# Prologue and attention ends of a two-layer gated cross-attention kernel reordered, with idle matmuls, and layer 0's exponentials all taken by head on ScalarE

**Profile.** The page is one execution under the profiler, slowest core; times in us unless marked ns, Lnnn a source line. Parts: engine busy times, 40 slices in busy tenths (PEclk is TensorE's granted clock), DMA queues, the critical chain, the costliest instruction groups (busy, mean ns, idle before and its releaser), DMA issues.

```text
span 523.4 us, 11050 instructions
## 1 busy us (share of the span) xinstructions
PE 484.4 (93%) x3381; PEld 433.9 (83%) x3382; DVE 294.6 (56%) x685; ACT 223.7 (43%) x613; POOL 207.6 (40%) x304
## 2 busy tenths in 40 slices
PE   2699999999989989999999999999789999999995
PEld 1578888888778889999999999998679898989884
DVE  0477988888852463422212222121599998998754
ACT  1148778677651113122221222210367665666631
POOL 4468778778620042222222222211242343432222
PEclk9999999999995699999999999999999999999999
DMA  7999704108051165665565655631400000000001
GB/s 187 272 322 311 239 10 154 49 10 262 20 193 37 56 211 195 208 190 178 205 214 207 200 171 200 217 106 39 160 2 2 11 10 20 11 20 21 11 22 40
DMA packets 50810, 65.35 MB, mean 125 GB/s; under 512 B 4926, under 2 KB 42298, under 8 KB 50778
## 3 DMA queue, kind: packets, MB, share of 16 engines
q1 hardware_dynamic: 44954, 56.09, 34.2%
q0 software_dynamic: 2416, 6.43, 3.5%
q10 hardware_dynamic: 3408, 2.44, 1.4%
HBM read 57.73 MB, written 7.21 MB: 124 GB/s over the span
## 4 chain that ended last, share of the span: by engine, by line
PE 76%; DVE 9%; issue 6%; ACT 3%; SPq 2%; DMA 2%; POOL 1%; DVEq 0%; ACTq 0%; POOLq 0%
PE o_ps L708 15%; PE o_ps L526 11%; PE score_ps L697 8%; PE pt_ps L697 8%; PE pt_ps L510 6%; PE in_ps L487 6%; PE out_ps L606 5%; PE score_ps L568 4%; PE out_ps L541 2%; PE out_ps L591 2%; DVE mx_sb L1185 2%; PE score_ps L564 2%; DVE s_sb L1194 1%; DMA gb<-n_L_ffn_expert_bias_dram 1%; PE in_ps L683 1%
## 5 line engine op out<-in xcount | busy, mean ns | idle before, releaser
L708 PE MATMUL o_ps<-wide,hT 128*128 x368 | 83.3, 379 | 0.7 <-DVE ys_sb L1363 0.7
L526 PEld LDWEIGHTS o_ps<-vblk,pt_sb 124*128 124x128 f32 x640 | 79.6, 194 | 4.6 <-ACT pt_sb L741 3.2
L526 PE MATMUL o_ps<-vblk,pt_sb 124*128 124x51 f32 x640 | 79.4, 271 | 1.8 <-ACT pt_sb L741 1.7
L708 PEld LDWEIGHTS o_ps<-wide,hT 128*128 128x128 f32 x368 | 68.1, 190 | 9.4 <-issue 1.1
L741 ACT ACTIVATE pt_sb<-pt_ps 124x640 f32<-124x640 f32 x64 | 44.9, 701 | 36.5 <-PE pt_ps L510 36.1
L899 POOL DMA_INDIRECT expert_y<-ys_sb,row_u x23 | 23.3, 1012 | 82.2 <-DVE ys_sb L1363 82.2
L907 POOL TENSOR_TENSOR po_ve<-po_mv,power 128x1 f32<-128x1 f32 x32 | 7.1, 221 | 108.0 <-DVE po_mv L1254 108.0
L510 PE MATMUL pt_ps<-cst,s_sb 128*124 128x128 f32 x320 | 46.8, 278 | 0.5 <-ACT pt_sb L741 0.3
L941 POOL TENSOR_TENSOR wide<-wide,rt_sb 128x616 f32<-128x616 f32 (+1 forms) x32 | 44.7, 1399 | 3.1 <-DMA wide<-in_fside_Bx16xSxS_dram 3.1
L697 PEld LDWEIGHTS score_ps<-xnT_sb,w_sb 128*128 128x128 f32 x384 | 44.7, 192 | 1.4 <-ACT xnT_sb L741 0.8
L697 PE MATMUL score_ps<-xnT_sb,w_sb 128*128 128x128 f32 x384 | 44.9, 275 | 0.6 <-ACT xnT_sb L741 0.6
(11 more groups left out here) (174 smaller groups left out, 856.7 us busy)
## 6 DMA issues: line engine op xcount, KB each, us to landing
w_sb<-in_L_ffn_w_dram SPq DMA_DIRECT2D x23, 1024.0 KB, 4.8
wide<-in_fside_Bx16xSxS_dram SPq DMA_DIRECT2D x8, 1232.0 KB, 12.0
wide<-in_L_ffn_w_dram SPq DMA_DIRECT2D x8, 1024.0 KB, 7.0
w_sb<-expert_y SPq DMA_DIRECT2D x8, 256.0 KB, 4.5
out_dram<-x_sb SPq DMA_DIRECT2D x16, 128.0 KB, 1.9
b2t_sb<-in_L_ffn_b_dram SPq DMA_DIRECT2D x12, 128.0 KB, 2.9
b2s_sb<-in_L_ffn_b_dram SPq DMA_DIRECT2D x11, 128.0 KB, 2.9
x_sb<-in_x_dram SPq DMA_DIRECT2D x4, 256.0 KB, 9.0
```

The costliest lines, as they stand in the source:

```text
L526: t = nc.tensor.matmul(o_ps[:, b, at:at + WH * HV], pt_sb[0:TW, kv % 2, w * P:(w + 1) * P], vblk[0:TW, b, w, c, :, :].rearrange("p h e -> ...
L708: i = nc.tensor.matmul(o_ps[:, 0, 0:D], hT_sb[parity][:, f, :], w2_sb[:, bass.ds(e * (FC * D) + f * D, D)], start=(f == 0), stop=(f == FC ...
```

**Starting point.**

| what | before |
|---|---|
| time, median of 3 runs | 522.25 us |
| profiled execution, its time | 525.29 us |
| its span | 523.4 us |
| TensorE busy | 484.4 us (93%) |
| ScalarE busy | 223.7 us (43%) |
| GpSimd busy | 207.6 us (40%) |
| 50 to 90 us (layer 0's pipeline): TensorE, VectorE, ScalarE, GpSimd busy of 40 | 39.78, 34.05, 30.67, 31.91 us |
| 130 to 160 us: granted TensorE clock | 0.91 |
| 160 to 170 us (end of layer 0's attention): granted clock | 0.50 |
| 170 to 180 us: granted clock | 0.58 |
| 505 to 523 us (end of layer 1's attention): granted clock | 1.00 |

**Computes.**

```python
x = x + tanh(g_xattn[0]) * L0_xattn(layernorm(x), ctx, ctx, bias[B,16,1024,77], mask)   # bias + causal + padding, softmax
x = x + tanh(g_ffn[0])   * L0_ffn(layernorm(x))       # top-1 of 8 experts: relu(x w1[e] + b1[e]) w2[e] + b2[e]
x = x + tanh(g_xattn[1]) * L1_xattn(layernorm(x), ctx, ctx)                             # no bias, no mask
x = x + tanh(g_ffn[1])   * (real(ifft(fft(layernorm(x)) @ (wr + i*wi))) + bias)
```

**Change tried.** In layer 0 ScalarE exponentiates all eight heads one by one, with the maximum as bias operand, and GpSimd's subtraction and its semaphore are gone. In the prologue the first half of the first bias pair is loaded ahead of the small loads and of two weight matrices; TensorE waits for the small loads only after the first tile's queries and the second tile's transpose; the context and keys get buffers of their own (the context) or borrow another (the keys); weight transposes, value preparation and row preparation move one step later; 28 matmuls on zeros stand ahead of everything, and 3 and 5 idle ones beside the key projection. In the draining steps of both layers idle matmuls are placed differently. In the routing, one of two GpSimd multiplications goes to VectorE. GpSimd adds the output bias row later.

```diff
@@ sync: loads
             load_x(0, 0, 2)
-            load_raw(2)
-            load_raw(3)
+            load_bias(0, (0,))
             ... (four small loads)
-            load_bias(0)
+            load_raw(2)
+            load_raw(3)
+            load_bias(0, (1,))
@@ tensor: attend
                 transpose_x(1, 1)
                 if l == 0:
+                    pe.wait_ge(small_in, 16 * 4)
+                    ... (the four small transposes, moved here)
                     pe.wait_ge(s["kbd_ready"], QH)
@@ tensor: step
-                    late = isinstance(j, int) and 4 * j + k > UNITS + LAG_V
+                    late = isinstance(j, int) and 4 * j + k > UNITS
-                    if l == 0 and isinstance(j, int) and 4 * j + k == 0:
+                    if l == 0 and isinstance(j, int) and 4 * j + k == 1:
                         turn_weights(2, 4)
                     if tail:
+                        if 4 * j + k in (UNITS + 1, UNITS + 2):
+                            keep_warm(score_ps[:, 0, :], 3)
                         weigh(j, k)
-                            if late:
-                                keep_warm(score_ps[:, 0, :], 4)
+                            if isinstance(j, int) and 4 * j + k == UNITS + 4:
+                                keep_warm(score_ps[:, 0, :], 2)
                         post(j, k, tail)
+                        if isinstance(j, int) and 4 * j + k in (UNITS + 4, UNITS + 6):
+                            keep_warm(score_ps[:, 0, :], (4 * j + k - UNITS) // 2 - 1)
-                            if late:
+                            if isinstance(j, int) and 4 * j + k in (UNITS + 3, UNITS + 5, UNITS + 7):
                                 keep_warm(score_ps[:, 0, :], 3)
@@ tensor: prologue
+            def keep_warm_blank(n):
+                for i in range(n):
+                    nc.tensor.matmul(score_ps[:, 0, 0:P], on_sb[:, 0, 0:P], on_sb[:, 0, P:2 * P], start=True, stop=True)
+            pe.wait_ge(warm_ready, 1)
+            keep_warm_blank(28)
             pe.wait_ge(cst_in, 16)
             turn_weights(0, 2)
             turn_context(0)
+            keep_warm(o_ps[:, 0, :], 3)
             project_keys(0)
-            pe.wait_ge(small_in, 16 * 4)
-            ... (the four small transposes)
+            keep_warm(o_ps[:, 0, :], 5)
             attend(0)
-            keep_warm(score_ps[:, 0, :], 8)
+            keep_warm(score_ps[:, 0, :], 6)
@@ scalar: step
-                        for h in range(QH if l == 0 else UH, UH):
-                            v = s_sb[:, kk, h * KEYS:(h + 1) * KEYS]
-                            nc.scalar.activation(v, v, ACT.Exp, bias=mx_sb[:, kk, h:h + 1])
                         if l == 0:
-                            act.wait_ge(subbed, 4 * j + k)
-                        n = QK if l == 0 else UK
-                        nc.scalar.activation(s_sb[:, kk, 0:n], s_sb[:, kk, 0:n], ACT.Exp).then_inc(s["exp_done"], 1)
+                            for h in range(UH):
+                                v = s_sb[:, kk, h * KEYS:(h + 1) * KEYS]
+                                i = nc.scalar.activation(v, v, ACT.Exp, bias=mx_sb[:, kk, h:h + 1])
+                        else:
+                            i = nc.scalar.activation(s_sb[:, kk, 0:UK], s_sb[:, kk, 0:UK], ACT.Exp)
+                        i.then_inc(s["exp_done"], 1)
@@ gpsimd: step
-                    if l == 0 and unit_on(j, k):
-                        pool.wait_ge(s["maxed"], 4 * j + k + 1)
-                        v = s_sb[:, k, 0:QK].rearrange("p (h k) -> p h k", h=QH)
-                        nc.gpsimd.tensor_tensor(v, v, mx_sb[:, k, 0:QH].unsqueeze(2).to_broadcast([P, QH, KEYS]),
-                                                ALU.add).then_inc(subbed, 1)
@@ routing: gpsimd, then vector
-            nc.gpsimd.tensor_scalar(hi_hot[:, :, 1, :], one, cst[:, C_TOKEN:C_TOKEN + 1], None, ALU.mult
-                                    ).then_inc(high_made, 1)
+            dve.wait_ge(one_made, 1)
+            nc.vector.tensor_scalar(hi_hot[:, :, 1, :], one, cst[:, C_TOKEN:C_TOKEN + 1], None, ALU.mult
+                                    ).then_inc(hots_made, 1)
```

More of the change, by code:

```diff
@@ L90, in flamingo_kernel @@
         pt_sb = sb("pt_sb", [P, 2, NW * P])
+        ctx_t_sb = sb("ctx_t_sb", [P, DC * B * (CTX_COPIES) * KEYS])
         xn_sb = sb("xn_sb", [P, B, D])
@@ L155, in flamingo_kernel @@
         flat = s_sb[:, :, :].rearrange("p a c -> p (a c)")
-        ptf = pt_sb[:, :, :].rearrange("p a c -> p (a c)")
+        ctxf = ctx_t_sb[:, :]
         ctx_at = 4 * UP - B * D
@@ L160, in flamingo_kernel @@
         gw_raw = flat[0:NE, ctx_at - 256:ctx_at]
-        ctxT = ptf[:, 0:DC * B * CTX_COPIES * KEYS].rearrange("p (cb n) -> p cb n", cb=DC * B)
-        kb_at = DC * B * CTX_COPIES * KEYS
-        kb_sb = ptf[:, kb_at:kb_at + DC * B * KEYS].rearrange("p (c n) -> p c n", c=DC)
+        ctxT = ctxf[:, 0:DC * B * CTX_COPIES * KEYS].rearrange("p (cb n) -> p cb n", cb=DC * B)
+        kb_sb = oT_sb[:, :, :, :].rearrange("p b c t -> p (b c t)")[:, 0:DC * B * KEYS].rearrange("p (c n) -> p c n", c=DC)
         arT, aiT = wfr, wfi
@@ L194, in flamingo_kernel @@
         l1w_in, l1q_in, dft_in, ctx1_in = [sem(n) for n in ("l1w_in", "l1q_in", "dft_in", "ctx1_in")]
-        tg_ready, rows_ready = sem("tg_ready"), sem("rows_ready")
+        warm_ready, rows_ready = sem("warm_ready"), sem("rows_ready")
         flags_made = sem("flags_made")
@@ L205, in flamingo_kernel @@
         L = [{n: sem(f"{n}_{l}") for n in names} for l in range(2)]
-        subbed, in_x, fb_done = sem("subbed"), sem("in_x"), sem("fb_done")
+        in_x, fb_done = sem("in_x"), sem("fb_done")
         hots_made, route_done, slots, row_ready = [sem(n) for n in ("hots_made", "route_done", "slots", "row_ready")]
@@ L293, in load_raw, with load_bias @@
                 sp.dma_start(raw[i], W["kqvo"[i]].rearrange("(c p) n -> p c n", c=DC)).then_inc(raw_in[i], 16)
-            def load_bias(i):
-                for b in range(B):
+            def load_bias(i, batches=range(B)):
+                for b in batches:
                     at = i * PAIR + b * HEADS * 2 * KEYS
@@ L498, in attend @@
                 if l == 0:
+                    pe.wait_ge(small_in, 16 * 4)
+                    for c in range(DC):
+                        nc.tensor.transpose(pt_ps[:, 1, c * NE:(c + 1) * NE], gw_raw[:, c * P:(c + 1) * P],
+                                            ident[0:NE, 0:NE])
+                    nc.tensor.transpose(pt_ps[:, 1, DC * NE:DC * NE + NE * FC], b1_raw,
+                                        ident[0:NE * FC, 0:NE * FC]).then_inc(sm_done, 1)
                     pe.wait_ge(s["kbd_ready"], QH)
@@ L551, in step @@
                         pe.wait_ge(wT_ev, 4)
-                        pe.wait_ge(sm_ev, 2)
+                        pe.wait_ge(sm_ev, 3)
                     if l == 1 and isinstance(j, int) and 4 * j + k == 0:
@@ L572, in step @@
                         t.then_inc(s["scored"], 1)
-                    if l == 0 and isinstance(j, int) and 4 * j + k == 0:
+                    if l == 0 and isinstance(j, int) and 4 * j + k == 1:
                         turn_weights(2, 4)
-                    if l == 0 and isinstance(j, int) and 4 * j + k in (1, 2):
+                    if l == 0 and isinstance(j, int) and 4 * j + k in (2, 3):
                         pe.wait_ge(wT_ev, 3)
-                        prepare_values(0, 4 * j + k - 1)
+                        prepare_values(0, 4 * j + k - 2)
                     if tail:
+                        if 4 * j + k in (UNITS + 1, UNITS + 2):
+                            keep_warm(score_ps[:, 0, :], 3)
                         weigh(j, k)
@@ L665, in _ @@
                 if t == 0:
-                    pe.wait_ge(high_made, 2)
+                    pe.wait_ge(high_made, 1)
                 if t % 4 == 0:
-                    pe.wait_ge(hots_made, 1 + t // 4 + 1)
+                    pe.wait_ge(hots_made, 2 + t // 4 + 1)
                 i = nc.tensor.matmul(o_ps[:, 1, 2 * P:2 * P + 2 * MT], lo_hot[:, t, :],
@@ L765, in attend @@
                 keep_q(0, 0)
[L766 to L772, removed]
                 def step(j, k):
@@ L792, in step @@
                         act.wait_ge(s["maxed"] if l == 0 else s["s_taken"], 4 * j + k)
-                        for h in range(QH if l == 0 else UH, UH):
-                            v = s_sb[:, kk, h * KEYS:(h + 1) * KEYS]
-                            nc.scalar.activation(v, v, ACT.Exp, bias=mx_sb[:, kk, h:h + 1])
                         if l == 0:
-                            act.wait_ge(subbed, 4 * j + k)
-                        n = QK if l == 0 else UK
-                        nc.scalar.activation(s_sb[:, kk, 0:n], s_sb[:, kk, 0:n], ACT.Exp).then_inc(s["exp_done"], 1)
+                            for h in range(UH):
[4 more added lines that the diff above has]
+                        i.then_inc(s["exp_done"], 1)
```

(26 more changed lines are left out.)

**Estimate beforehand.** The prediction took TensorE to bound the kernel, with gains only where it waits or runs slowly. From 522.25 us it took 6 (prologue), 6 (end of layer 0) and 1 (routing), added 1 (exponentials): about 510 us, between 504 and 518.

**Effect.** The edit saved 1.4% of the run time.

The changed kernel takes 514.89 us (median of 6 runs, 514.53 to 517.71) against 522.51 us (6 runs, 520.59 to 525.04): ratio 0.9861, 95% interval 0.9826 to 0.9896. Forecast were 510 us and a range of 504 to 518. The ratios in this document leave out runs more than 1.5% above their kernel's fastest, which 15 of 42 later runs of the kernel before are, so a ratio and the medians over all runs, given beside it, can tell different sizes.

What follows compares the result with a forecast made beforehand.

Steps and rivals of the forecast that it cites:

- TensorE bounds layer 0's pipeline: Layer 0's pipeline: TensorE is busy 39.78 of 40 us, so work taken off GpSimd gains nothing by itself.
- Prologue, 6 us: Prologue: first tile starts about 2 us sooner and 28 matmuls ahead make TensorE fast by then; 6 us gained.
- End of layer 0, 6 us: End of layer 0's attention: idle matmuls keep the clock full; half of 14 us, less 1 for them, gains 6 us.
- Routing, 1 us: Routing: TensorE waits 1.18 us for GpSimd's second product; moving a product gains 1 us.
- Four more exponentials, 1 us over 32 units: Layer 0's units: exponentials by head add about 0.65 us of ScalarE each, should just fit; 1 us allowed over 32 units.
- The rival: Layer 0's pipeline: ScalarE bounds it, adding 10 us; only 3 gained elsewhere, near 529 us; slower by over 0.5%: 0.04.
- Layer 1 within 0.5 us: Layer 1's end: already at full clock, so its time stays within 0.5 us.

**Why the prediction was right in direction and too large.**

**Main cause.** The gain hangs on the idle matmuls in the draining steps, which keep TensorE at 2.4 GHz behind layer 0's attention; without them nothing of it is left. The profiled run before had a granted clock of 0.50 there from about 154 to 178 us; the run after had 1.00. From the drain's first output projection to the first routing matmul it took 27.09 us before and 19.62 after. With the old placement put back into the changed kernel, it took 522.96 us, no less than the kernel before; with the new placement alone the kernel before fell from 523.0 to 519.53 us. The rest is mainly the prologue. With everything but its idle matmuls the kernel took 517.42 us, and with them 514.89.

The forecast was 510 us; measured was 514.89. Two terms were too large. The end of layer 0 was to give 6 us and gave 3.5 by itself. Prologue, routing and exponentials together were also to give 6 and gave 4.6 on top of it (519.53 to 514.89). The split depends on the order: without the new placement they gave nothing (522.96 us beside 523.0). Point by point:

- **TensorE bounds layer 0's pipeline, so GpSimd's work is free there.** Held: from the eighth unit's scores (52.03 us before, 47.71 after) to the drain (151.47, 147.13) it takes 99.4 us in both, while GpSimd's busy time falls from 31.91 to 24.75 of 40 us.
- **Prologue, 6 us.** Mechanism right, size wrong: 4.3 in the profiled pair. The first tile does start about 2 us sooner and the first scores run at 20.3 us (forecast: near 20). The forecast took TensorE for slow until about 34 us in the kernel before; it was fast from about 31, where 20 matmul passes took 2.53 us against 2.41 in the kernel after. Two more things take the rest. TensorE stops for 1.95 us before 27.68, waiting for the copy of the output weights, now behind eight exponentials on ScalarE. And the clock, at full speed until 20 us, fell to 0.50 between 20 and 24, so that the second tile's queries took 2.07 us again. Even the 4.3 is partly luck: in two other traces with the old prologue the drain's first output projection starts at 150.00 and 149.11 us instead of 151.47, since TensorE became fast before the second tile's queries (1.16 us instead of 2.08). The means of three traces with the old and three with the new prologue differ by 2.7 us.
- **End of layer 0, 6 us.** The mechanism was right, and in the profiled pair the term was even low: 7.5 us. As a term of the medians it was too large: the new placement alone gave 3.5. It was read from one profiled run of before and set off against the median of other runs. That run, at 525.29 us, was 3 us above the median. Its mean granted clock is 0.977, as low as in the slowest group of 42 later runs of the same kernel, which have 0.976 to 1.00:

| mean granted clock of a run of before | runs | median us (range) |
|---|---|---|
| 0.976 to 0.977 | 24 | 524.8 (522.5 to 527.9) |
| 0.982 to 0.987 | 12 | 521.6 (519.7 to 523.9) |
| 0.992 to 1.00 | 6 | 519.0 (516.3 to 520.3) |

  Where the clock happens to stay up, there is little left to save: the fastest group has 519.0 us without the new placement, about what the new placement alone gives (519.53). The clock isn't all of the spread, as runs at one reading still differ by up to 5.4 us. The profiled pair shows 10.8 us (525.29 to 514.53) and the medians 7.6; that difference is 3 of the 5 us by which the forecast was too large. The Trainium skill, "TensorE: Matmul & The Clock Gate", section "What's actually happening", says that the activity window is free-running and doesn't reset when a kernel starts, so the point of transition varies. The table agrees with such a varying point; no run here shows the window itself.
- **Routing, 1 us.** Wrong: 0.1. From the first routing matmul to the value preparation it takes 10.48 us before (178.56 to 189.04) and 10.41 after (166.75 to 177.16). Before, the chain ran through GpSimd's two products; after, it runs through VectorE's product and its four comparisons behind it (first two rows before, last two after):

```profile
185.30 2.10 POOL hi_hot L997
187.40 1.18 POOL hi_hot L999
173.52 1.06 DVE hi_hot L1342
174.58 2.42 DVE lo_hot L1345 x4
```

  That is 3.28 us replaced by 3.48. TensorE's wait of 1.18 us for GpSimd is gone and its matmuls there start 1.25 us sooner, but the last of them wait for the last comparison. The step that failed is that a product taken off one engine was counted as gone, when it went in front of work that became the chain.
- **Four more exponentials, 1 us over 32 units.** The size was about right, the place not: the pipeline in its middle pays nothing. The drain pays 0.64 us once, where the value product waits for ScalarE: 1.44 us of gap instead of 0.80, both in the kernel before with only this changed and in the changed kernel with the old drain. While the pipeline fills, the kernel before with only this changed loses 0.6 us more. Undoing only this in the changed kernel gave 515.86 us, against 514.89, so the times show no cost. The rival, ScalarE as the bound of the pipeline for 10 us, didn't come. The forecast had ScalarE at 95% by a unit of 3.57 us, but a unit takes about 4.0 there, and ScalarE was busy 35.65 of 40 us (89%) after and 30.67 (77%) before. The Trainium skill, "ScalarE: Activation LUTs", section "What ACT_TABLE_LOAD costs", gives about 280 ns + 0.833 ns per element for an ACTIVATE with a pointer bias, an estimate of 344 ns at 77 elements; the trace has 356.
- **Layer 1 within 0.5 us.** Wrong: behind the routing the changed kernel is 1.1 us longer (345.95 us against 344.84). About 0.7 lies in its drain: TensorE's first output projection there comes 11.43 us sooner than before (491.51 against 502.94), its last transpose of normalized rows only 10.73 sooner (507.61 against 518.34). The clock was full there already, so the newly placed idle matmuls had nothing to save. That they are the cost is argued; no run changed the two drains apart.

**What stays open.** The new drain saves 3.5 us on the kernel before and 8.1 us on the changed one. Part is seen: the changed kernel with the old drain has the wider gap (1.44 us), and in its profiled run the clock also fell to 0.52 between 369 and 375 us, at the start of layer 1's attention. Smaller falls stand at that place in the trace with the new drain alone, where the stretch behind routing is 2.7 us longer than before, and in the one without the prologue's idle matmuls. Why the clock falls at that place in some runs and not in the profiled pair was not tried, and neither was the new prologue alone.

**What to carry to other kernels.**

Before summing from one profile, compare that run's own time and mean granted clock with the other runs: if the clock differs from run to run, a term read from a slow stretch is worth its average over the runs, not its size in that trace. Two traces with the same code ahead of a point show how much of a difference there is chance. In this drain of short dependent steps the clock fell though no gap of TensorE was longer than 0.80 us, and filling the first gap alone made the fall later and shorter. Where the clock is full anyway, idle matmuls have nothing to save. Work moved from one engine to another gains only if it doesn't land ahead of something that the same chain waits for.

**What the runs showed of the hardware.**

- In these traces the granted clock reads 1.00 up to the first fall, even where TensorE runs at half speed: it reads 1.00 over the first 30 us of the kernel before, while eight query matmuls take 2.08 us there and 0.92 later. The duration of a known group is the safer reading. The first 10 us of the kernel after, with the 28 idle matmuls (56 passes), show the speed rise: 18 passes in 3.85 us, then 21 in 3, then 21 in 2, at a reading of 1.00 throughout.

```profile
0.00:5.00 5.00, 3.85 (x18) 3.86 (x20) 0.01 (x1) 1.30 (x2) 3.92 (x12) 1.00 0.51 115
5.00:8.00 3.00, 3.00 (x21) 3.00 (x21) 0.00 (x0) 0.00 (x0) 0.00 (x0) 1.00 0.97 208
8.00:10.00 2.00, 2.00 (x21) 2.00 (x20) 0.00 (x0) 0.00 (x0) 0.00 (x0) 1.00 0.76 219
```

- A clock once raised can fall while TensorE is far from idle. Kernel after: 1.46 us busy of 2 at 16 to 18, 0.29 of 1 at 19 to 20, and at 21 us the clock is at 0.50 although TensorE is then busy throughout.

```profile
16.00:18.00 2.00, 1.46 (x12) 1.13 (x12) 1.28 (x5) 0.38 (x1) 0.98 (x3) 1.00 0.40 106
19.00:20.00 1.00, 0.29 (x2) 0.20 (x2) 0.94 (x4) 0.57 (x2) 0.11 (x1) 1.00 0.88 277
21.00:22.00 1.00, 1.00 (x5) 0.49 (x3) 0.00 (x0) 0.00 (x0) 1.00 (x1) 0.50 1.09 330
```

- One kernel on one core spreads from 516.3 to 527.9 us over 42 runs, and the medians follow the mean granted clock (524.8 us at 0.976 to 0.977, 519.0 at 0.992 or more). In its prologue the same code became fast before the second tile's queries in two traces and behind them in a third, which moved the drain by up to 2.4 us at a reading of 1.00. The changed kernel spreads from 514.5 to 517.7 over 6.
